# A fused adaLN, Mamba and mixture-of-experts kernel: a rearranged prologue, part of the scan's input products on GpSimd, and scratch rows laid out anew

## The edit

In the prologue the loads go out on two queues and in pieces: the modulation weights as columns 0 to 511 and the rest, x in quarters, each with a semaphore of its own. The shift and scale of the first norm are still made as columns (8 matmuls instead of 48); the other four modulation rows are made as 2 x 512 rows with the two conditions as the stationary operand (4 matmuls instead of 32 with broadcast weights), worked on at 2 partitions, written to DRAM and loaded back broadcast to 128 partitions. The two sequences are measured, normalized and turned one after the other, and the projections wait only for the first.

In the scan, states 2, 6, 10 and 14 of each chunk (SHARED) have their `drive` taken from VectorE: ScalarE copies the spread row of B out of PSUM (`spread_B`) and GpSimd multiplies it with `du` (`share`). LAG goes from 3 to 4, the states' ring from 2 to 4 buffers (HR), the products' ring from 4 to 2 (PR). `drive` of state 0 of the next chunk goes ahead of the last `scan` of a chunk. C is written to DRAM twice, so that one load of a row has 16 source rows with 8 copies of each instead of 8 with 16; B is stored by part, and a load of it takes 96 rows in one dimension. The zero fill of the experts' rows goes in pieces half as large, twice as many. GpSimd gates the 4 chunks of the first sequence alone, VectorE the 4 of the second after the scan. In the stage behind it each `turn_h2` stands ahead of one `outward_y`, and `logits` behind it.

```diff
-LAG = 3
+LAG = 4
 RC = 4
+HR = 4
+PR = 2
+SHARED = (2, 6, 10, 14)
+OWN = DS - len(SHARED)
...
-ZS = 4
+ZS = 2
...
-        B_dram = nc.dram_tensor("B_parts_scratch", (NB * DXB, PARTS, L), BF16, kind="Internal").ap()
+        rows_dram = nc.dram_tensor("mod_rows_scratch", (NB, 4 * DM), F32, kind="Internal").ap()
+        B_dram = nc.dram_tensor("B_parts_scratch", (NG, PARTS, 32, L), BF16, kind="Internal").ap()
         A_dram = nc.dram_tensor("A_scratch", (DIN, DS), F32, kind="Internal").ap()
-        C_dram = nc.dram_tensor("C_scratch", (NB * DIN, L), F32, kind="Internal").ap()
-
+        C_dram = nc.dram_tensor("C_scratch", (2 * NB * DIN, L), F32, kind="Internal").ap()
+
+        C_twice = C_dram.rearrange("(h d s) n -> h d s n", d=2, s=DS)
+        C_rows = C_dram.rearrange("(h s) n -> h s n", s=DS)
...
         stk = take(2 * L, BF16).rearrange("p (r n) -> p r n", r=2)
         du = take(2 * L).rearrange("p (r n) -> p r n", r=2)
         dbu = take(2 * L).rearrange("p (r n) -> p r n", r=2)
-        hst = take(2 * L).rearrange("p (r n) -> p r n", r=2)
-        prod = take(RC * L).rearrange("p (r n) -> p r n", r=RC)
+        hst = take(HR * L).rearrange("p (r n) -> p r n", r=HR)
+        prod = take(PR * L).rearrange("p (r n) -> p r n", r=PR)
...
-            sp.dma_start(x_tok[:, :, :], x_dram).then_inc(x_in, 16)
-            sp.dma_start(cT_sb, cT.rearrange("(k p) n -> p k n", p=P)).then_inc(small_in, 16)
-            sp.dma_start(wmod_sb, wmod.rearrange("(k p) n -> p k n", p=P)).then_inc(small_in, 16)
-            sp.dma_start(ident[:, :], consts[:, 0:P]).then_inc(small_in, 16)
-            sp.dma_start(iota8[:, :], consts[:, CI8:CI8 + NE]).then_inc(small_in, 16)
-            sp.dma_start(iota_s[:, :], consts[:, CIS:CIS + NS]).then_inc(small_in, 16)
...
-                             (wout_sb[:, :, :], wout), (gate_sb[:, :, :], gate)):
+            wmod_rows = wmod.rearrange("(k p) n -> p k n", p=P)
+
+            def x_rows(q):
+                sp.dma_start(x_tok[:, 4 * q:4 * q + 4, :], x_dram[:, 4 * q:4 * q + 4, :]).then_inc(x_in[q], 16)
+
+            sp.dma_start(wmod_sb[:, :, 0:2 * DM], wmod_rows[:, :, 0:2 * DM]).then_inc(wmod_col_in, 16)
+            x_rows(0)
+            x_rows(1)
+            sp.dma_start(wmod_sb[:, :, 2 * DM:6 * DM], wmod_rows[:, :, 2 * DM:6 * DM]).then_inc(wmod_row_in, 16)
+            x_rows(2)
+            x_rows(3)
+            for dst, src in ((wdd_sb, wdd), (wB_sb, wB)):
+                sp.dma_start(dst, src.rearrange("(k p) n -> p k n", p=P)).then_inc(wa_in, 16)
+            sp.dma_start(wdt_sb, wdt).then_inc(wa_in, 16)
+            sp.dma_start(wC_sb, wC.rearrange("(k p) n -> p k n", p=P)).then_inc(wC_in, 16)
+            for dst, src in ((wz_sb[:, :, :], wz), (wout_sb[:, :, :], wout), (gate_sb[:, :, :], gate)):
                 sp.dma_start(dst, src.rearrange("(k p) n -> p k n", p=P)).then_inc(w_in, 16)
-            sp.dma_start(wdt_sb, wdt).then_inc(w_in, 16)
-            sp.dma_start(row[:, :], rows).then_inc(w_in, 16)
...
-            sp.sem_inc(B_out, 16)
-            sp.wait_ge(mod_step, 9)
+            sp.sem_inc(B_out, 16 * PARTS)
+            sp.wait_ge(mod_mm, 2)
+            sp.dma_start(row, rows).then_inc(w_in, 16)
+            sp.wait_ge(mod_step, 10)
+            sp.dma_start(rows_dram.rearrange("b (i n) -> b i n", i=4), mod_rows).then_inc(rows_out, 16)
+            sp.wait_ge(rows_out, 16)
+            sp.dma_start(grow[:, :, :, :].rearrange("p b i n -> p (b i n)"),
+                         rows_dram.rearrange("b n -> (b n)").unsqueeze(0).broadcast_to([P, NB * 4 * DM])).then_inc(grow_in, 16)
             with sp.Fori(0, NB) as b:
                 def C_to_dram(c):
                     sp.wait_ge(C_copied, b * CH + (c + 2))
-                    sp.dma_start(C_dram[bass.ds(b * DIN + c * P, P), :], C_st[:, c % 2, :]).then_inc(C_out[c % 2], 16)
+                    for d, landed in enumerate((C_out[c % 2], C_again[c % 2])):
+                        sp.dma_start(C_twice[bass.ds(b * (DIN // DS) + c * HC, HC), d], C_st[:, c % 2, :]).then_inc(landed, 16)
...
-                sp.dma_start(B_dram[bass.ds(b * DXB, P), :, :], B_parts).then_inc(B_out, 16)
+                for part in range(PARTS):
+                    sp.dma_start(B_dram[bass.ds(b * CH, CH), part], B_parts[:, part, :]).then_inc(B_out, 16)
...
-            for i in range(NG * 4, NZ):
+            for i in range(NG * 8, NZ):
                 zeros(i)
             sp.sem_inc(prod_done, RC)
 
             def B_of(g2, r):
                 sp.dma_start(stk[0:PARTS * 32, r, :],
-                             B_dram[bass.ds((g2 * 2 + r) * 32, 32), :, :].rearrange("i a n -> a i n")).then_inc(stk_in[r], 16)
+                             B_dram[bass.ds(g2 * 2 + r, 1)].rearrange("g a i n -> (g a i) n")).then_inc(stk_in[r], 16)
 
             def C_of(g2, last):
                 for r in range(2):
                     for k in range(DS):
                         sp.wait_ge(prod_done, g2 * (2 * DS) + (r * DS + k + 1))
                         sp.dma_start(crep[:, k % RC, :],
-                                     C_dram.rearrange("(h s) n -> h s n", s=DS)[bass.ds((g2 * 2 + r) * HC, HC), k, :]
-                                     .unsqueeze(1).broadcast_to([HC, DS, L])).then_inc(crep_in[k % RC], 16)
-                        if k % 4 == 2:
-                            zeros((g2 * 2 + r) * 4 + k // 4)
+                                     C_rows[bass.ds((g2 * 2 + r) * 2 * HC, 2 * HC), k, :]
+                                     .unsqueeze(1).broadcast_to([2 * HC, DS // 2, L])).then_inc(crep_in[k % RC], 16)
+                        if k % 2 == 0:
+                            zeros((g2 * 2 + r) * 8 + k // 2)
...
-            pe.wait_ge(small_in, 16 * 7)
-            pe.transpose(PS[0:DIN // BLK, 7, 0:P], col[:, AL:NCOL], ident[:, :]).then_inc(acol_mm, 1)
+            pe.wait_ge(wmod_col_in, 16)
             pe.wait_ge(silu_c, 1)
-            pe.wait_ge(c_wide, KD * NB)
-            for j in range(6 * KD):
+            for j in range(2 * KD):
                 for k in range(KD):
                     m = pe.matmul(PS[:, 0, NB * j:NB * j + NB], wmod_sb[:, k, P * j:P * j + P], sc[:, k, :],
                                   start=k == 0, stop=k == KD - 1)
-            for b in range(NB):
-                for i, which in enumerate((2, 5, 4, 3)):
-                    for k in range(KD):
-                        m = pe.matmul(PS[:, 1 + 2 * b + i // 2, DM * (i % 2):DM * (i % 2) + DM], sc_wide[:, k, b, :],
-                                      wmod_sb[:, k, DM * which:DM * which + DM], start=k == 0, stop=k == KD - 1)
             m.then_inc(mod_mm, 1)
-
...
+            pe.wait_ge(ident_in, 16)
+            pe.wait_ge(small_in, 16 * 4)
+            pe.transpose(PS[0:DIN // BLK, 1, 0:P], col[:, AL:NCOL], ident[:, :]).then_inc(acol_mm, 1)
...
-                m = pe.transpose(PS[:, 6, P * c:P * c + P], conv_by[:, c, :], ident[:, :])
+                m = pe.transpose(PS[:, 2, P * c:P * c + P], conv_by[:, c, :], ident[:, :])
             m.then_inc(w_conv_mm, 1)
...
+            pe.wait_ge(wmod_row_in, 16)
             pe.wait_ge(acol_turned, 1)
-            pe.wait_ge(w_conv_done, 1)
-            pe.sem_inc(h_done, 4)
-            with pe.Fori(0, NB) as b:
+            for half in range(2):
+                for k in range(KD):
+                    m = pe.matmul(PS[0:NB, 3 - 2 * half, :], sc[:, k, :], wmod_sb[:, k, HF * (half + 1):HF * (half + 2)],
+                                  start=k == 0, stop=k == KD - 1)
+            m.then_inc(mod_mm, 1)
+            for b in range(NB):
+                if b:
+                    pe.wait_ge(w_conv_done, 1)
+                    pe.wait_ge(mod_step, 6)
                 for j in range(2):
                     pe.wait_ge(xn_done, b * 8 + (4 * j + 4))
-                    pe.wait_ge(h_done, b * 4 + (2 * j + 2))
                     for k in range(KD):
                         for t in range(4):
-                            m = pe.transpose(PS[:, 4 + 2 * j + k, P * t:P * t + P], xn[:, j, t, P * k:P * k + P], ident[:, :])
+                            m = pe.transpose(PS[:, 4 * (1 - b) + 2 * j + k, P * t:P * t + P], xn[:, j, t, P * k:P * k + P], ident[:, :])
                     m.then_inc(turned, 1)
...
-            pe.wait_ge(w_in, 16 * 10)
-            pe.wait_ge(h_done, 4 + 2 * 4)
+            pe.wait_ge(wa_in, 16 * 5)
+            pe.wait_ge(h_done, 4)
...
                 def x_of():
+                    pe.wait_ge(h_done, NB * 4)
                     pe.wait_ge(u_done, b * CH + 2)
                     project(2, KD, lambda k: wx_sb[:, k, :], h_cols, x_mm)
...
-                pe.wait_ge(dbu_done, n)
+                if k - 1 in SHARED:
+                    pe.wait_ge(spread_in, g2 * (2 * len(SHARED)) + (r * len(SHARED) + shared_to(k)))
+                else:
+                    pe.wait_ge(dbu_done, g2 * (2 * OWN) + (r * OWN + owned_to(k) + 1))
...
                 for half in range(2):
```

(201 more changed lines are left out.)

63 lines of the change are left out of this document (12 added, 51 removed).

## What the kernel has to compute

```python
x = hidden                                   # (2, 1024, 256)
mod = (silu(c) @ wmod).reshape(2, 6, 1, 256)
sa, ca, ga, sb, cb, gb = (mod[:, i] for i in range(6))
ga = (2 * (ga >= 0) - 1) * maximum(abs(ga), 0.25)      # gb the same way
h = layernorm(x) * (1 + ca) + sa
# mamba(h): din = 512 channels, 16 states each
xs, z, Bm, Cm, dt = h @ Wx.T + bx, h @ Wz.T + bz, h @ WB.T, h @ WC.T, h @ Wdd.T @ Wdt.T + bdt
delta = softplus(dt + bdt)
u = silu(causal_conv4(repeat(xs)) + conv_b)
A = -exp(A_log)
for t in range(1024):                        # per channel d and state s
    hs = exp(delta[t] * A) * hs + delta[t] * u[t] * Bm[t]
    y[t] = sum_s(hs * Cm[t])
y = (y + u * D) * silu(z)
x = x + ga * (y @ Wout.T + bout)
h = layernorm(x) * (1 + cb) + sb
# 8 experts, the best 2 of each token, weights by a softmax over those two
x = x + gb * sum_e(weight_e * ((silu(h @ w0[e]) * (h @ w1[e])) @ wo[e]))
```

## Where the time went without the edit

| | |
|---|---|
| time, median of 3 runs | 987.6 us (986.39 to 990.71) |
| profiled execution: its time, its span | 985.8 us, 984.0 us |
| mean granted TensorE clock | 0.926 |
| busy share PE, DVE, ACT, POOL | 77%, 69%, 30%, 44% |
| chain that ended last, by engine | PE 41%; DVE 16%; issue 13%; DMA 12%; POOL 9%; ACT 7% |

### Its profile

The page is one execution under the profiler, slowest core; times in us unless marked ns, Lnnn a source line. Parts: engine busy times, 40 slices in busy tenths (PEclk is TensorE's granted clock), DMA queues, the critical chain, the costliest instruction groups (busy, mean ns, idle before and its releaser), DMA issues.

```text
span 984.0 us, 10288 instructions
## 1 busy us (share of the span) xinstructions
PE 761.4 (77%) x2296; PEld 375.1 (38%) x2297; DVE 680.1 (69%) x910; ACT 291.5 (30%) x328; POOL 437.3 (44%) x232
## 2 busy tenths in 40 slices
PE   3688999377777677778778778787408999999995
PEld 3543333122222222222222222266404666666663
DVE  3526774499999999999999999947613444444442
ACT  0167773233333333333333333301102111111110
POOL 0100000276776867777686776731750222232222
PEclk9799999599999999998999989999558999999998
DMA  8033520555555555555555555566271222223220
GB/s 256 2 70 115 136 85 1 179 174 196 168 192 197 180 191 191 171 175 203 194 184 185 197 173 169 204 216 222 93 252 39 44 45 42 42 42 51 42 36 1
DMA packets 71334, 131.78 MB, mean 134 GB/s; under 512 B 9680, under 2 KB 45840, under 8 KB 71312
## 3 DMA queue, kind: packets, MB, share of 16 engines
q1 hardware_dynamic: 64160, 123.05, 38.2%
q0 software_dynamic: 7152, 8.48, 5.0%
HBM read 92.77 MB, written 35.46 MB: 130 GB/s over the span
## 4 chain that ended last, share of the span: by engine, by line
PE 41%; DVE 16%; issue 13%; DMA 12%; POOL 9%; ACT 7%; SPq 1%; POOLq 0%; ACTq 0%; DVEq 0%; PEldq 0%
PE PS L622 14%; DVE pool L983 13%; DMA hT<-C_scratch 10%; PE PS L428 7%; PE PS L638 7%; POOL pool L1232 6%; ACT PS L757 4%; PE PS L554 3%; PE PS L523 3%; POOL expert_in_scratch L1275 2%; PE PS L630 2%; PE PS L390 1%; PE PS L395 1%; PE PS L610 1%; DMA col<-in_cols 1%
## 5 line engine op out<-in xcount | busy, mean ns | idle before, releaser
L1232 POOL TENSOR_TENSOR pool<-pool,hT 128x1024 f32<-128x1024 f32 x128 | 300.7, 2354 | 140.0 <-DVE pool L983 130.5
L523 PE MATMUL PS<-pool,ident 128*128 128x512 f32 x512 | 265.2, 642 | 57.9 <-POOL pool L1232 57.3
L983 DVE TENSOR_TENSOR_SCAN pool<-PS,pool 128x1024 f32<-128x1024 f32 x128 | 291.0, 2278 | 0.0
L757 ACT ACTIVATE PS<-pool,negA 128x1024 f32 (+1 forms) x128 | 143.1, 1118 | 302.7 <-DVE pool L983 302.7
L976 DVE TENSOR_TENSOR pool<-PS,pool 128x1024 f32<-128x1024 f32 x128 | 156.6, 1223 | 48.6 <-PE PS L505 38.0
L523 PEld LDWEIGHTS PS<-pool,ident 128*128 128x128 f32 x512 | 95.0, 199 | 177.7 <-POOL pool L1232 101.5
L622 PE MATMUL PS<-pool,uT 128*128 x312 | 142.5, 600 | 0.8 <-ACT uT L815 0.4
L1294 POOL DMA_INDIRECT out<-uT,ptab x39 | 60.6, 1553 | 184.6 <-DVE uT L1180 177.4
L505 PE MATMUL PS<-pool 96*128 96x512 bf16 x256 | 82.8, 407 | 67.0 <-DVE pool L976 54.2
L1154 DVE TENSOR_TENSOR uT<-uT,PS 128x512 f32<-128x512 f32 x39 | 26.9, 689 | 92.7 <-PE PS L622 89.9
L505 PEld LDWEIGHTS PS<-pool 96*128 96x128 bf16 x256 | 19.4, 102 | 168.2 <-DVE pool L976 127.9
(11 more groups left out here) (159 smaller groups left out, 666.8 us busy)
## 6 DMA issues: line engine op xcount, KB each, us to landing
hT<-C_scratch SPq DMA_DIRECT2D x128, 512.0 KB
expert_in_scratch<-zrow SPq DMA_DIRECT2D x34, 522.0 KB, 8.4
pool<-in_w SPq DMA_DIRECT2D x16, 512.0 KB, 10.3
uT<-expert_in_scratch SPq DMA_DIRECT2D x39, 130.5 KB, 2.1
Y<-Y SPq DMA_DIRECT2D x32, 128.0 KB, 2.4
C_scratch<-Y SPq DMA_DIRECT2D x8, 512.0 KB, 2.6
Y<-in_wo SPq DMA_DIRECT2D x8, 512.0 KB, 10.5
x_tok<-in_x SPq DMA_DIRECT2D x1, 2048.0 KB, 8.3
```

What stands on the lines that cost most here:

```text
L523: m = pe.matmul(PS[:, 6 + half, :], ident[:, :], prod[:, k % RC, HF * half:HF * half + HF], start=False, stop=k == DS - 1)
L757: act.activation(pair(2 * (k % 2)).unsqueeze(1), delta[:, bass.ds(g2 * 2 + r, 1), :], ACT.Exp, scale=decay[:, bass.ds(g2 * (2 * DS) + n, 1 ...
L983: dve.tensor_tensor_scan(hst[:, k % 2, :], pair(2 * (k % 2)), dbu[:, k % 2, :], 0.0, ALU.mult, ALU.add).then_inc(scan_done, 1)
L1232: gp.tensor_tensor(prod[:, k % RC, :], hst[:, k % 2, :], crep[:, k % RC, :], ALU.mult).then_inc(prod_done, 1)
```

## On the chip

Change in run time: -4.2%.

The changed kernel takes 945.83 us (median of 4, 942.44 to 951.12) against 987.17 us (the median of four; 987.6 was that of three): a ratio of 0.958, with a 95% interval of 0.953 to 0.963, so 41 us less.

The account below looks back on a forecast made before the run. VectorE was taken to bound the scan. From 987.6 us the prediction took 32 for the scan, 20 for the earlier first projection and 7 for the wait for B, giving about 928 us, range 906 to 950 us.

Parts of the forecast that it names:

- The scan: Scan: moving 32 of VectorE's 128 drives to GpSimd shortens it from roughly 462 us to 430 us, 32 us less.
- some 20 us for waits: Scan: about 20 us added for late handovers between VectorE (409 us) and GpSimd (405 us), and for filling and draining.
- The price of a product on GpSimd: Scan: each of GpSimd's 32 added products costs what its present ones do, 2353 ns; 172 products make 405 us.
- The prologue: Before the projections: with a quarter of the row matmuls, the first projection starts near 33 us instead of 53.64, 20 us less.
- a shorter wait for B: Scan's start: TensorE's 13.59 us wait for the first rows of B shrinks by about 7 us over more transfer engines.
- Behind the scan: After the scan: four gates on VectorE cost some 4 us, and TensorE's new order returns about as much.
- The rival: Scan: TensorE falls to 1.2 GHz, scan 553 us, some 91 more, about 1052 us in all; slower given 0.02.

## Review

### Why the prediction was right in its range, and where two of its steps missed

**The main cause.** The kernel got 41 us faster because VectorE, which bounds the scan, lost 32 of its 128 drives to GpSimd, and because the projections start 24 us earlier; but two other parts of the change give some 24 to 27 us back. With the sharing alone taken out the kernel took 976.5 us instead of 945.8, so the sharing is worth 30.7 us. The first projection begins at 29.6 us instead of 53.6; this gain is read from the trace, as no run took the prologue back. With each store of C laid over 128 rows that follow one another the kernel took 929.8 us, with TensorE's old order behind the scan 934.8, with both 922.2: the two losses are 16.0 and 11.0 us alone, 23.6 together.

**The number.** 928 us was forecast and 945.8 measured, 4 us inside the range of 906 to 950 us. That it stayed inside is in part luck: the two losses were not in the sum, while scan and prologue gave 9.6 us more than forecast (5.6 and 4.0 us); without these the time would have been some 955 us. The profiled execution alone, 951.12 us, lies outside.

**The scan: right in mechanism, and the size of the sharing too.** The prediction put VectorE at 409 us of work and GpSimd at 405, added some 20 us for waits between two engines that are equally full, and expected 430 us where it counted roughly 462, 32 less. From the first drive to the last product, the marks nearest to its 462 us, the traces have 462.5 us before and 424.7 after, 37.8 less; the stage as a whole went from 466.9 to 429.3. With the sharing alone taken out the stage took 460.6 us, so the sharing made 31.3 us of it, close to the 32. It took 38.7 us off VectorE's busy time, and 7.4 us went into waits; the prediction had raised the waits from some 14 us (462 less 448) to 20. The other 6.3 us come from the new buffers, order and layouts, which the prediction did not price in the scan. The layout of C alone, undone, costs 5 to 9 us; that of B 3.7 in one trace, no more than the same scan differs by between two kernels. The price of a product on GpSimd, taken from its present ones (2353 ns), held: 2363 ns.

**The prologue: right where it was read, wrong in what follows.** Expected was a first projection near 33 us; it came at 29.6. The step that failed is the silent one behind it: that the projections would keep their length but for a shorter wait for B (7 us expected, 3.7 measured, and by the runs that differ in B's layout alone 1.6). They grew from 128.9 to about 140 us (145.6 in the profiled execution, whose granted clock was lower there). The prediction has no term for C's second store; in the kernel before, nothing waited for a store of C, and one landed 2.6 us after its issue. But the second went, like the first, to 8 blocks of 16 rows, and such a store kept only half of the transfer engines busy: a DMA share of 0.51 at 192 GB/s and 8 or 9 packets under way, where 128 leading rows reached 0.91, 307 GB/s and 15 to 17 packets. The Trainium skill, "DMA: Bandwidth & Descriptors", section "Why a DMA increments its semaphore by 16 and not by 1", says that a transfer is spread over the largest number of engines up to 16 that divides the slowest dimension of both sides; the trace agrees, with 8 or 9 packets under way for a leading 8. Twice the bytes over half the engines made a chunk of C late for its buffer, and the chain that ended last has 16.2 and 13.9 us of C's store landing in it, one for each sequence, and 8.7 us ahead of z. With the same bytes over 128 rows the projections took 125.0 us, close to the 124.5 without the second store and 3.9 less than before. Less the wait for B that is 115.6 us against 115.3, so the earlier start then reaches the scan in full.

**Behind the scan: wrong.** The prediction set 4 us of gates on VectorE off against a gain of the new order on TensorE, and got zero. The stage grew by 10.8 us. The gates cost nothing: with the old order back and the gates kept, it took 89.9 us against 89.6. The order was the loss. Four tiles' output projections now stand behind turnings that need the second norm of earlier tiles, so TensorE waits 3.4 and 3.1 us at 618 and 633 us with ready work behind the wait. After these gaps its granted clock was 0.58 and 0.60, and eight matmuls took 3.3 us instead of 1.9. The first scatter of GpSimd starts 46.8 us after the stage begins instead of 39.4, and the chain of scatters ends the stage; of the other 3.4 us, 2.9 are a longer wait inside that chain (3.59 us, 0.73 before). The prediction gave no row for what the new order returns, and did not ask which of two neighbours in the queue is ready first. The logits also stand right behind their own turning now; how much of the 11.0 us is theirs was not separated.

**The rival: not met.** The prediction named TensorE at 1.2 GHz throughout the scan as the strongest way to a slower kernel; the granted clock in the scan was 0.94 of full, 0.95 before.

### What to carry to other kernels

Giving a bounding engine's work to one with room can be priced from the rows, if the handovers are priced too: here 38.7 us less of VectorE's busy time made the scan 31.3 us shorter. When one transfer's layout is changed to spread its loads, look at the leading dimension of the store as well, and at which buffer its landing frees. In one engine's queue put the work that is ready ahead of the work that waits, even if both are needed soon; here the other way round cost 11.0 us.

### What the runs showed that was not expected

Loads of C over 16 rows kept the transfer engines far busier than loads over 8 for the same traffic: a DMA share of 0.75 at 201 GB/s in the scan (the kernel with the old order on TensorE) against 0.56 at 196 GB/s with C put back. A packet of 4096 bytes took 222 ns there and 159 ns with 8 rows (medians of the transfer records), so much of the higher share is packets that take longer. The scan gained only 5 to 9 us by it, so the share of busy time is no measure of what such a spread is worth. Why a packet takes longer there was not tried.
